# The last block's V projected in two halves, with the second to last tile's scores between them, bank by bank

### What is the reference?

```python
q = (queries @ Wq + bq).reshape(N, L, H, D)          # 4, 128, 16, 32
k = (keys @ Wk + bk).reshape(N, S, H, D)             # 4, 2048, 16, 32
v = (values @ Wv + bv).reshape(N, S, H, D)
sm = jnp.einsum('nlhd,nshd->nlhs', q, k) / math.sqrt(D)
sm = jax.nn.softmax(sm, axis=1)
attn = jnp.einsum('nlhs,nshd->nlhd', sm, v).reshape(N, L, H * D)
x = x + (attn @ Wo + bo)
# then x = x + local_attention(layernorm(x)); x = x + routed_ffn(layernorm(x))
```

### Which lines change?

On TensorE the projection of the last block's V (`project_v`) is cut into its two tiles' halves. The first half and the weighing of the fourth to last tile stay behind the scores of the third to last tile; then come the scores of the second to last tile, one bank (one row group of 32) after the other, each with its own wait for that bank's exponentials and its own signal; then V's second half, and then the last tile's scores as before. VectorE takes V's halves and the maxima in the matching order, and takes the maxima of the second to last tile with a wait for each bank. No operation is left out or added; the 16 score products of that tile are issued by bank and no longer across the banks.

```diff
--- before.py
+++ after.py
@@ -200,7 +200,7 @@
             "qkv2_done", "qkv2_ready", "v2_ready", "s2_done", "s2_ready", "p2_exp"))
         pt_done, pt_ready, o2_done, o2_read, heads_out, heads_in = (sem(n) for n in (
             "pt_done", "pt_ready", "o2_done", "o2_read", "heads_out", "heads_in"))
-        last_s_done = sem("last_s_done")
+        last_s_done, bank_s_done = sem("last_s_done"), sem("bank_s_done")
         lg_done, lg_taken, lg_ready = sem("lg_done"), sem("lg_taken"), sem("lg_ready")
         oh_ready, pref_done, plan_ready, xf_ready, scattered = (sem(n) for n in (
             "oh_ready", "pref_done", "plan_ready", "xf_ready", "scattered"))
@@ -640,10 +640,13 @@
                 nc.vector.tensor_tensor(v_raw[:, t % 4, :], ps_proj[t % 2][:, :], bv_row[:, :], ALU.add
                                         ).then_inc(v_ready, 1)
 
-            def maxima(n, t):
-                dve.wait_ge(s_done, n * T + t + 1)
+            def maxima(n, t, bankwise=False):
+                if not bankwise:
+                    dve.wait_ge(s_done, n * T + t + 1)
                 banks = score_banks(n, t)
                 for k in range(G):
+                    if bankwise:
+                        dve.wait_ge(bank_s_done, k + 1)
                     if banks is ps_last and k == G - 1:
                         dve.wait_ge(last_s_done, 1)
                     nc.vector.tensor_reduce(nmax[:, t % 2, :].rearrange("p (g k) -> p k g", k=G)[:, k, :],
@@ -786,12 +789,12 @@
                 batch(n, FIRST)
                 assert own[1] == DVE_CHAIN, own
             chain(start + (NB - 1) * DVE_CHAIN, 0)
-            for t in range(AFTER, T - 1):
-                sums(NB - 1, t - 1)
-                maxima(NB - 1, t)
-                if t == AFTER:
-                    take_v(NB - 1, T - 2)
-                    take_v(NB - 1, T - 1)
+            sums(NB - 1, T - 4)
+            maxima(NB - 1, T - 3)
+            take_v(NB - 1, T - 2)
+            maxima(NB - 1, T - 2, bankwise=True)
+            sums(NB - 1, T - 3)
+            take_v(NB - 1, T - 1)
             maxima(NB - 1, T - 1)
             sums(NB - 1, T - 2)
             sums(NB - 1, T - 1)
@@ -993,9 +996,9 @@
                                 k += 1
                     last.then_inc(k_done, 1)
 
-            def project_v(n, b):
+            def project_v(n, b, parts=range(TPB)):
                 pe.wait_ge(wkv_split, 3)
-                for i in range(TPB):
+                for i in parts:
 
                     pe.wait_ge(k_ready, n * 2 * BLK + 2 * b + i + 1)
                     k = 0
@@ -1022,6 +1025,17 @@
                         last = mm(ps_s[k][:, g, :], kt[r, b % 2, g, rows], q_now[r, g, :], start=True, stop=True,
                                   skip_group_check=True)
                 last.then_inc(s_done, 1)
+
+            def bank_scores(t):
+                rows = slice((t % TPB) * P, (t % TPB + 1) * P)
+                for k in range(G):
+
+                    pe.wait_ge(exp_done, (NB * T - 3) * G + k + 1)
+                    r = slice(DH * k, DH * (k + 1))
+                    for g in range(G):
+                        last = mm(ps_s[k][:, g, :], kt[r, (BLK - 1) % 2, g, rows], q_now[r, g, :], start=True, stop=True,
+                                  skip_group_check=True)
+                    last.then_inc(bank_s_done, 1)
 
             def last_scores(some):
                 rows = slice((TPB - 1) * P, TPB * P)
@@ -1168,12 +1182,12 @@
                 for _ in range(count):
                     mm(bank[:, 0:P], ident[:, :], ident[:, :], start=True, stop=True, skip_group_check=True)
 
-            for t in range(AFTER, T - 1):
-                scores(NB - 1, t)
-                if t == AFTER:
-                    project_v(NB - 1, BLK - 1)
-                    weigh(NB - 1, t - 1)
-            last_scores(range(G - 1)).then_inc(s_done, 1)
+            scores(NB - 1, T - 3)
+            project_v(NB - 1, BLK - 1, [0])
+            weigh(NB - 1, T - 4)
+            bank_scores(T - 2)
+            project_v(NB - 1, BLK - 1, [1])
+            last_scores(range(G - 1)).then_inc(s_done, 2)
             weigh(NB - 1, T - 3)
             last_scores(range(G - 1, G)).then_inc(last_s_done, 1)
             read_bank = ps_s[1][:, :, :].rearrange("p g l -> p (g l)")
```

### What did one profiled run look like?

One profiled execution on the slowest core, in us unless ns is written; L12 is line 12 of the kernel. 1 busy time (PEld: TensorE's weight loads), 2 busy tenths in 40 slices (PEclk: granted clock), 3 DMA queues, 4 the chain that ended last, 5 costly groups with the idle time before them and its releaser, 6 DMA issues.

```text
span 792.9 us, 20708 instructions
## 1 busy us (share of the span) xinstructions
PE 758.2 (96%) x8396; PEld 660.4 (83%) x8396; DVE 441.8 (56%) x817; ACT 453.3 (57%) x2147; POOL 176.1 (22%) x143
## 2 busy tenths in 40 slices
PE   4999999999999999999999999999997869999996
PEld 4888888888788888797888879788886659999985
DVE  6456454555466454646655464665543354777774
ACT  1368667876468787656768774577765004243420
POOL 4023225222123233211332221223321020000000
PEclk9999999999999999999999999999999988999998
DMA  8171133011113301101333011122402986699930
GB/s 306 55 266 55 55 82 108 29 56 55 55 55 81 108 28 45 62 31 55 82 102 87 29 55 55 55 68 68 107 3 78 383 295 162 241 370 396 399 124 13
DMA packets 42160, 94.26 MB, mean 119 GB/s; under 512 B 13006, under 2 KB 13006, under 8 KB 42064
## 3 DMA queue, kind: packets, MB, share of 16 engines
q1 hardware_dynamic: 40768, 89.77, 33.8%
q0 software_dynamic: 1296, 3.15, 1.6%
HBM read 71.90 MB, written 22.32 MB: 119 GB/s over the span
## 4 chain that ended last, share of the span: by engine, by line
PE 88%; issue 5%; ACT 3%; DMA 2%; DVE 1%; POOL 1%; SPq 0%; POOLq 0%; ACTq 0%
PE ps_proj L991 23%; PE ps_proj L1005 22%; PE ps_s L1022 9%; PE ps_s L1241 8%; PE ps_pv L1049 8%; PE ps_pv L1255 6%; ACT e_sb L478 3%; PE ps_m L1120 3%; PE ps_m L967 2%; PE ps_m L1103 2%; PE ps_m L1070 1%; DMA slots<-x_row,slot_i 1%; DMA ctx_raw<-in_ctx_t 1%; PE ps_m L1140 1%; PE ps_m L1109 1%
## 5 line engine op out<-in xcount | busy, mean ns | idle before, releaser
L478 ACT ACTIVATE e_sb<-ps_s,nmax 128x128 f32<-128x128 f32 x1012 | 355.2, 404 | 174.7 <-DVE nmax L649 174.7
L478 ACT ACTIVATION_READ_ACCUMULATOR e_sb<-ps_s,nmax 128x1 f32 x1012 | 246.4, 244 | 0.0
L649 DVE TENSOR_REDUCE nmax<-ps_s 128x4 f32<-128x512 f32 x253 | 157.3, 686 | 71.1 <-PE ps_s L1022 71.1
L386 POOL TENSOR_TENSOR v_scaled<-v_raw,rz 128x512 f32<-128x512 f32 x64 | 68.0, 1062 | 432.7 <-issue 251.8
L991 PE MATMUL ps_proj<-ctx_hi,wk_hi 128*128 128x256 f32 x512 | 149.1, 291 | 4.9 <-POOL ctx_lo L371 4.9
L991 PE MATMUL ps_proj<-ctx_lo,wk_hi 128*128 128x256 f32 x512 | 145.9, 285 | 0.0
L991 PE MATMUL ps_proj<-ctx_hi,wk_lo 128*128 128x256 f32 x512 | 145.8, 285 | 0.0
L991 PEld LDWEIGHTS ps_proj<-ctx_hi,wk_hi 128*128 128x128 f32 x512 | 99.2, 194 | 8.4 <-POOL ctx_lo L371 5.3
L1005 PE MATMUL ps_proj<-wv_hi,ctx_hi 128*128 128x512 f32 x256 | 104.2, 407 | 0.0
L1005 PE MATMUL ps_proj<-wv_lo,ctx_hi 128*128 128x512 f32 x256 | 99.9, 390 | 0.0
L1005 PE MATMUL ps_proj<-wv_hi,ctx_lo 128*128 128x512 f32 x256 | 99.7, 390 | 0.0
(11 more groups left out here) (151 smaller groups left out, 872.8 us busy)
## 6 DMA issues: line engine op xcount, KB each, us to landing
w<-in_w SPq DMA_DIRECT2D x18, 2048.0 KB, 10.3
slots<-x_row SPq DMA_DIRECT2D x32, 513.0 KB, 6.6
ctx_raw<-in_ctx_t SPq DMA_DIRECT2D x32, 512.0 KB, 4.1
xs<-slots SPq DMA_DIRECT2D x9, 513.0 KB, 6.0
wqkv<-in_wqkv_t SPq DMA_DIRECT2D x1, 3072.0 KB, 14.6
b<-in_b SPq DMA_DIRECT2D x9, 256.0 KB, 11.7
wkv_raw<-in_wk SPq DMA_DIRECT2D x1, 1024.0 KB, 5.6
wq_sb<-in_wq SPq DMA_DIRECT2D x1, 1024.0 KB, 7.6
```

Of the source, the lines that this page charges most:

```text
L386: nc.gpsimd.tensor_tensor(out=v_scaled[:, t % 2, :].rearrange("p (h d) -> p h d", d=DH), in0=v_raw[:, t % 4, :].rearrange("p (h d) -> p h ...
L478: last = nc.scalar.activation(e_sb[:, t % 2, h * L:(h + 1) * L], banks[k][:, g, :], ACT.Exp, bias=nmax[:, t % 2, h:h + 1], scale=1.0, accu ...
L649: nc.vector.tensor_reduce(nmax[:, t % 2, :].rearrange("p (g k) -> p k g", k=G)[:, k, :], banks[k][:, :, :], AX, ALU.max, negate=True).then ...
```

### How long did it take before?

| what | value |
| --- | --- |
| time, median of 3 runs | 798.98 us (798.91 to 799.65) |
| the profiled execution: own time, span | 794.61 us, 792.9 us |
| busy share of the span: TensorE, ScalarE, VectorE, GpSimd | 96%, 57%, 56%, 22% |
| chain of work that ended last, by engine | TensorE 88%, ScalarE 3%, VectorE 1% |
| V of the last block begins | 586.10 us |
| second to last tile: first exponential | 594.89 us |
| last tile: first exponential, its weighing | 600.39 us, 607.79 us |

### What was predicted before the run?

ScalarE's exponentials were taken to set the pace, then TensorE's in-order fillers: from 599.6, last bank, fillers and weighing sum to a last weighing at about 607.7 against 607.79, net nothing. Forecast 799.0 us, range 798.0 to 800.4.

### Faster or slower?

The edit hardly moved the run time (+0.25%).

The changed kernel took 801.53 us (median; 799.48 to 804.56), the kernel before 798.98 us (798.18 to 800.80). The ratio is 1.0025, with a 95% interval of 1.0016 to 1.0034: slower by about 2.0 us (1.3 to 2.7); the two medians lie 2.55 us apart, within that interval. 799.0 us was predicted, with 800.4 as the upper end.

What follows compares the result with a forecast made beforehand.

Steps and rivals of the forecast that it cites:

- ScalarE's 2.16 us of idle time go: End of cross attention: ScalarE's 2.16 us idle between the third to last and second to last tile's exponentials is removed.
- Most of that comes back in front of the last tile: Last tile's scores wait for V's second half behind the banks; its exponentials start 0.7 us earlier, not 2.16.
- The gain forecast for the start of the last exponentials: On ScalarE, the last tile's exponentials start 0.7 us earlier, after a weighing ending at 599.6.
- The fillers take the rest: TensorE's in-order fillers before the last weighing take the gain; it starts at about 607.7, against 607.79 before.
- the forecast net of nothing, give or take half a microsecond: Whole change: fillers take ScalarE's gain, so net nothing within half a microsecond; within 0.2% given chance 0.79.
- half of it is about 2.83 us: TensorE, V's second half behind the banks: about 2.83 us, half of 5.66, running from about 593.9 to 596.7.
- the forecast size: Second to last tile's four single banks on TensorE: about 1.0 us each, instead of 1.17 for all together.
- The forecast's way to a slower kernel: Banks cost full 1.12 us plus exponential waits, V's copy and later waits as much again: 2 us, 801.0; slower 0.13.

### Why was the prediction wrong?

**The main cause.** TensorE's granted clock fell from its level of 2.4 GHz to that of 1.2 GHz during the last of the four single banks (the second to last tile's scores, bank by bank), and the second half of V's projection, which the change had put right behind them, ran on the lower level for most of its length: 4.42 us, against 3.01 where the clock was kept up. That half lies on the path to the last tile, so the stage from V's start to the last tile's weighing grew from 21.69 to 23.51 us, by 1.82 us, and the kernel slowed by a ratio of 1.0025 (1.0016 to 1.0034), about 2.0 us. With the changed order left as it is, and repeated products that nothing reads run beside each bank in two or three other row groups, the clock stayed at 1.00, the stage took 21.97 us, and the time came to 0.9997 (0.9980 to 1.0013) of before. So, by one trace each, 1.54 of the 1.82 us are the fall (1.41 in V's second half, 0.13 in the banks) and 0.28 the order. A second pair says the same of the other half of the change: V in two halves with the tile's scores whole between them left TensorE idle for 2.73 us, the clock fell, and the stage took 23.62 us; with that wait filled by 10 products that nothing reads (20 pieces in the trace) the clock stayed at 1.00 and it took 22.06 us.

**What TensorE did before it fell.** In the changed kernel TensorE's busy time reads 1.00 us of 1.00 and 0.76 of 1.00 in the two stretches before the fall, and its only wait there was 0.24 us. For some 4 us (589.19 to 593.15) it ran the four banks one behind the other, each in one row group of 32. The wait alone is not the cause: the kernel before waited 0.60 and 1.19 us in the same stage with the clock at 1.00. Nor are single banks alone: with V whole ahead of them and all exponentials done, so that 29 of the 32 pieces lay within 2.48 us, the clock stayed at 1.00. How much such work it takes was not measured. The Trainium skill, "TensorE: Matmul & The Clock Gate", Part 1, says that a monitor sets the clock by how busy TensorE has recently been, and knows two states, half and full rate. The two levels agree with the rows (0.50 and 1.00; a V product every 0.43 or 0.23 us). In these rows the profile's busy time gave no warning: it was nearly full when the clock fell.

**ScalarE's 2.16 us of idle time go: right.** The exponentials of the second to last tile start without a wait, 6.41 us after V's start instead of 8.79.

**Most of that comes back in front of the last tile: right in kind.** V's second half, its copy, the last scores and the weighing now stand between the banks and the last exponentials. The gain forecast for the start of the last exponentials was 0.7 us. With the clock kept up by the repeated products they start 13.82 us after V's start (600.15 - 586.33) instead of 14.29, a gain of 0.47 us. With the fall, the last exponentials start 15.36 us after V's start instead of 14.29, a loss of 1.07.

**The fillers take the rest: right.** TensorE has filler products, whose results nothing reads, in order ahead of the last weighing. At full clock the last weighing starts 0.98 us after its rows are scaled (607.32 to 608.30), so ScalarE's gain does not reach the end and the order costs the 0.28 us; the forecast net of nothing, give or take half a microsecond, holds there. With 5 fillers instead of 14 in the changed kernel the weighing follows GpSimd after 0.14 us.

**The step that failed: "half of it is about 2.83 us".** This term of the sum, V's second half, was halved from V's 24 products of before, which ran at full clock. It measured 4.42 us, because the clock had fallen; kept at full clock it took 3.01. What the four banks would do to the clock of the work behind them was not asked, and the range ended at 800.4 us. That the banks came out at the forecast size (about 4 us; they took 3.96) is in part luck: the first three took 2.47 us, less than the forecast 1.0 each, and a wait of 0.24 and a fourth bank of 1.25, under the falling clock, made up the rest. The forecast's way to a slower kernel had the right size, 801.0 us, but by luck: it named full bank times, V's copy and waits, and at full clock these left a loss of 0.28 us in the stage.

**What is left open.** In an execution of the changed kernel with fewer fillers, which has the same order up to there, that half took 5.49 us instead of 4.42, the fall lasting longer; how long falls are over many executions is not known. The 4.9 us between the spans of the two profiled executions are more than this stage explains: from the last weighing to the end of the span it is 185.1 us before and 189.0 after, and the transfer of the last routed rows is 2.78 us of that. In the six other traces this rest of the kernel takes 184.7 to 188.0 us, with a fall in the stage and without, so no link between it and the change shows. The clock also falls outside the stage, before as after (650 to 660 us in both traces, 618 to 622 only before); what that costs was not tested.

### What carries over to other kernels?

Cutting scores into banks to hand them on sooner makes TensorE run one row group of 32 at a time, and what stands behind them can then run at half its clock, as V's second half did here: after such a rearrangement read the granted clock by stretch before anything else, and size each term of a sum at the level that its place will have. Work that keeps several row groups busy, or fillers in a wait, can hold the clock where it lies on the path, but in-order fillers ahead of a waiting product also cap what an earlier stage can give. For a change of a few microseconds, measure a distance inside the stage: whole spans of single executions differed by more than the effect.

### What did the runs show of the hardware that was not expected?

- The clock fell while TensorE's busy time was nearly full, behind four single-row-group banks one after the other; with two or three more row groups at work beside them, over about the same time (3.83 and 3.96 us), it did not.
- Repeats in other row groups did not lengthen the four banks here: with them they took 3.83 us, without them 3.96 (0.24 of it a wait, and the end on the lower clock). Where nothing held the banks back, 29 of their 32 pieces took 2.48 us; there no repeats were run. The Trainium skill, "TensorEngine Tiling (Array Packing)", Overview, describes such tiles as independent smaller arrays with up to four times the rate at 32 rows; the trace of before agrees, with 32 pieces over four row groups in 1.17 us and 8 pieces in one in 1.12, about 3.8 times the rate.
- Changing between products over all 128 rows and products in one row group costs: three V products between two banks took 0.90 us instead of 0.69, the bank between them 1.09 instead of 0.82, and four rounds of bank and products 8.0 us.
